# A state-space block, two expert layers and an attention block on one core: the scan stage reordered, and the down products in plain fp32

### What does this kernel compute?

```python
x = x + mamba(layernorm(x))     # in_w, conv of 4 taps, xproj, dt; then the scan over 256 steps:
#   delta = softplus(ts @ dt_w + dt_b)
#   new = exp(A * delta) * state + delta * B * h        (256 channels, 16 states)
#   y   = einsum("bin,bn->bi", new, C) + D * h
x = x + moe(layernorm(x))
x = x + attention(layernorm(x)) # silu(x @ W_uv), squared relu of scores, W_out
x = x + moe(layernorm(x))       # the same expert weights again

def moe(x):                     # 8 experts of 352 columns, the top 2 chosen
    weights = top2(softmax(x @ router_w)), scaled to sum 1
    for e in range(8):
        inter = (x @ w_up[e]) * silu(x @ w_gate[e])
        out = out + w_e[:, None] * (inter @ w_down[e])
```

### What was edited?

- The C rows of the first four states are asked for before the B rows, the third load of the gate weights before both. States 0, 1, 2 and 4 (before: 0 and 1) get their B row from a product on TensorE (`pick`), so four rows instead of six come by DMA.
- The last two low parts of the gate weights are made on GpSimd in the first expert layer instead of in its loop over the states, and the gate products wait for the part that holds their columns. The high parts are copied at other states.
- Softplus: one of its operations moves to ScalarE, and its intermediate values lie in PSUM.
- Routing: four single-source operations on VectorE make the two weighted rows of each token half, and TensorE adds them while transposing; the rows are transposed one block earlier.
- The down product: the inner value is neither copied nor split, and each block is one fp32 product of unsplit weights instead of three fp32r products. The down weights are not split.
- The sum of the weighted shares is kept in PSUM, except at its last step.
- Filler products on TensorE (`warm`) come in other numbers and places.

```diff
 DIAG = (3, 5, 7, 9, 10, 12, 13, 15)
-BY_ROW = [n for n in range(2, NS) if n not in DIAG]
-B_ORDER = [0, 1] + BY_ROW + list(DIAG)
+PICK = (0, 1, 2, 4)
+BY_ROW = [n for n in range(NS) if n not in DIAG and n not in PICK]
+B_ORDER = list(PICK) + BY_ROW + list(DIAG)
 ND_SLOTS = 4
...
 UP_AT = (12, 14)
-GATE_AT = (4, 7)
-GATE_LOW_AT = (4, 7)
+GATE_AT = (2, 4, 7)
 BIAS_AT = 9
...
 PAIRS = NPOST // 2
-LAG = 2
 CLOSE = 3
-WT_AT = ("gate", 3)
-WEIGHTS_AT = 3
+WT_AT = ("up", 0)
+WEIGHTS_AT = 2
 NG = 3
...
 D_BANKS = (2, 0, 1, 5, 3)
-WARM = {"scan": 6, "norm0": 9, "norm1": 1, "norm2": 5}
+WARM = {"scan": 6, "stats": 4, "power": 7, "norm0": 5, "norm1": 1, "norm2": 5}
...
  d_b d_c0 d_c1 d_c2 d_wd d_wr d_wb d_out
- w_zero w_ident w_iota w_io8 w_one w_edge w_row w_cum w_cbias w_A w_gh w_gl w_uh w_ul w_rh w_rl w_vh w_vl w_dh w_dl w_q
- m_st m_ag m_var m_rstd m_xm m_xt m_xc m_ph m_tap m_tapa m_tapp m_h m_pg m_g m_xp m_xe m_dt m_abs m_e m_u m_na m_v m_p m_ln m_delta
- m_dx m_dxp m_brow m_xet m_btok m_dxt m_dxT m_diag m_dbxd m_dh m_dA m_dbx m_scan m_mulp m_mulv m_sum m_y m_yg m_out m_bs
+ w_zero w_ident w_iota w_io8 w_one w_edge w_row w_cum w_cbias w_A w_gh w_gl w_uh w_ul w_rh w_rl w_vh w_vl w_q
+ m_st m_ag m_var m_rstd m_xm m_xt m_xc m_ph m_tap m_tapa m_tapp m_h m_pg m_g m_xp m_xe m_dt m_abs m_e m_neg m_na m_v m_p m_ln m_delta
+ m_dx m_dxp m_t m_brow m_brow2 m_xet m_btok m_dxt m_dxT m_diag m_dbxd m_dh m_dA m_dbx m_scan m_mulp m_mulv m_sum m_y m_yg m_out m_bs
  n_xc n_st n_ag n_var n_rstd n_xm n_xt n_hi n_lo
- r_lg r_sum r_top r_ix r_half r_th r_w2 r_sp r_pw r_w
- f_G f_U f_sg f_in f_ih f_il f_wT f_wt f_rw f_dn f_tm f_ac f_fo f_to f_y
+ r_lg r_sum r_top r_ix r_if r_half r_th r_w2 r_w
+ f_G f_U f_sg f_in f_wT f_wt f_rw f_dn f_tm f_ac f_fo f_to f_y
  a_xt a_pb a_b a_q a_k a_pu a_u a_pv a_v a_sc a_rl a_sq a_av a_ua a_wo a_bs
...
             up_raw = raw_layer.enter_context(nc.sbuf_tensor("up_raw", [P, FW], F32))
-            down = raw_layer.enter_context(nc.sbuf_tensor("down", [P, NP, 2, H], F32))
         gate_lo = sb("gate_lo", [P, FW], F32R)
         up_lo = sb("up_lo", [P, FW], F32R)
-        down_lo = sb("down_lo", [P, NP, 2, H], F32R)
+        down = sb("down", [P, NP, 2, H])
         gate_hi = sb("gate_hi", [P, FW], F32R)
         up_hi = sb("up_hi", [P, FW], F32R)
-        down_hi = sb("down_hi", [P, NP, 2, H], F32R)
         uv_raw = sb("uv_raw", [P, 5 * P])
...
+        def shares_bank():
+
+            return two(bank(4))
+
         def x_bank(c):
...
             sp.dma_start(dtw[:], dt_w).then_inc(s["d_dtw"], 16)
-            for k in range(2):
+            for k in range(3):
                 sp.dma_start(gate_raw[:, quarters[k]], gate_w[:, quarters[k]]).then_inc(s[f"d_gate{k}"], 16)
...
+            c_rows_in(0)
+            first = len(PICK)
             sp.dma_start(b_rows[:].rearrange("p n t -> p (n t)"),
-                         bc[2 * T:(2 + len(BY_ROW)) * T].partition_broadcast(P)).then_inc(s["d_b"], 16)
-            c_rows_in(0)
-            sp.dma_start(gate_raw[:, quarters[2]], gate_w[:, quarters[2]]).then_inc(s["d_gate2"], 16)
+                         bc[first * T:(first + len(BY_ROW)) * T].partition_broadcast(P)).then_inc(s["d_b"], 16)
             for g in (1, 2):
...
             for n in range(NS - 1):
-                if n in GATE_LOW_AT:
-                    gate_low(2 + GATE_LOW_AT.index(n))
                 if n == BIAS_AT:
...
                 norm_pow(0, c)
-            for k in range(1, 4):
-                up_low(k)
-
-            def down_low(j):
-                pool.wait_ge(s["w_dh"], 1)
-                part = slice(j, min(j + 2, NP))
-                nc.gpsimd.tensor_tensor(down_lo[:, part], down[:, part], down_hi[:, part].bitcast(F32),
-                                        ALU.subtract).then_inc(s["w_dl"], 1)
-
-            for j in range(0, NP, 2):
-                down_low(j)
+            up_low(1)
+            gate_low(2)
+            up_low(2)
+            gate_low(3)
+            up_low(3)
+
             weigh(0)
...
             nc.scalar.activation(sp_e[:, 0], sp_e[:, 0], ACT.Exp, scale=-1.0).then_inc(s["m_e"], 1)
+            act.wait_ge(s["m_e"], 1)
+            nc.scalar.activation(sp_u[:, 0], sp_e[:, 0], ACT.Identity, bias=1.0).then_inc(s["m_t"], 1)
             act.wait_ge(s["m_na"], 1)
             nc.scalar.activation(sp_e[:, 1], sp_e[:, 1], ACT.Exp).then_inc(s["m_e"], 1)
+            act.wait_ge(s["m_e"], 2)
+            nc.scalar.activation(sp_u[:, 1], sp_e[:, 1], ACT.Identity, bias=1.0).then_inc(s["m_t"], 1)
             for it in range(IT):
-                act.wait_ge(s["m_e"], it + 1)
                 nc.scalar.activation(delta[:, it], sp_e[:, it], ACT.Ln, bias=1.0).then_inc(s["m_ln"], 1)
-            gate_high(1)
...
             act.wait_ge(s["m_btok"], 1)
-            diagonal(DIAG[0])
             for n in range(NS):
...
                 if n in GATE_AT:
-                    gate_high(2 + GATE_AT.index(n))
+                    gate_high(1 + GATE_AT.index(n))
+                if n == 0:
+                    diagonal(DIAG[0])
                 if n == 1:
-                    act.wait_ge(s["m_dx"], 1)
+                    act.wait_ge(s["m_dxt"], 1)
+                    nc.scalar.copy(dxT.rearrange("p c i -> p (c i)"), bank(4)).then_inc(s["m_dxT"], 1)
                     nc.scalar.copy(bank(6), dx[:].rearrange("p a t -> p (a t)")).then_inc(s["m_dxp"], 1)
-                    act.wait_ge(s["m_dxt"], 1)
-                    nc.scalar.copy(dxT.rearrange("p c i -> p (c i)"), bank(7)).then_inc(s["m_dxT"], 1)
                 if n in DIAG_AT:
...
             nc.scalar.copy(uv_hi[:], uv_raw[:]).then_inc(s["w_vh"], 1)
-            act.wait_ge(s["d_down"], 16)
-            nc.scalar.copy(down_hi[:], down[:]).then_inc(s["w_dh"], 1)
...
-            def inner_high(q, j):
-
-                act.wait_ge(s["f_in"], NP * q + j + 1)
-                nc.scalar.copy(inner_parts[:, 0, j], two(u_bank(j))).then_inc(s["f_ih"], 1)
-
             def weight_rows(q):
...
                         weight_rows(q)
-                    if j >= LAG:
-                        inner_high(q, j - LAG)
-                for j in range(NP - LAG, NP):
-                    inner_high(q, j)
...
             dve.wait_ge(s["m_dt"], IT)
-            nc.vector.tensor_scalar(sp_e[:, 1], bank(7)[:, 0:T], -1.0, None, ALU.mult).then_inc(s["m_u"], 1)
-            dve.wait_ge(s["m_u"], 1)
-            nc.vector.tensor_tensor(sp_e[:, 1], sp_e[:, 1], bank(7)[:, 0:T], ALU.min).then_inc(s["m_na"], 1)
+            z = [bank(6 + it)[:, 0:T] for it in range(IT)]
+            nc.vector.tensor_scalar(sp_e[:, 1], z[1], -1.0, None, ALU.mult).then_inc(s["m_neg"], 1)
+            dve.wait_ge(s["m_neg"], 1)
+            nc.vector.tensor_tensor(sp_e[:, 1], sp_e[:, 1], z[1], ALU.min).then_inc(s["m_na"], 1)
+
+            def over_zero(it):
+                dve.wait_ge(s["m_e"], it + 1)
+                if it:
+                    dve.wait_ge(s["m_na"], 1)
+                nc.vector.scalar_tensor_tensor(out=z[it], in0=z[it], scalar=0.0, in1=sp_e[:, it], op0=ALU.max,
+                                               op1=ALU.add).then_inc(s["m_v"], 1)
+
+            def rounding(it):
+                dve.wait_ge(s["m_t"], it + 1)
+                dve.wait_ge(s["m_v"], it + 1)
+                nc.vector.scalar_tensor_tensor(out=z[it], in0=sp_u[:, it], scalar=-1.0, in1=z[it], op0=ALU.add,
+                                               op1=ALU.subtract).then_inc(s["m_p"], 1)
+
             for it in range(IT):
-                dve.wait_ge(s["m_e"], it + 1)
-                nc.vector.scalar_tensor_tensor(out=sp_p[:, it], in0=bank(6 + it)[:, 0:T], scalar=0.0, in1=sp_e[:, it],
-                                               op0=ALU.max, op1=ALU.add).then_inc(s["m_v"], 1)
-                nc.vector.tensor_scalar(sp_u[:, it], sp_e[:, it], 1.0, -1.0, ALU.add, ALU.add).then_inc(s["m_u"], 1)
-            for it in range(IT):
-                dve.wait_ge(s["m_v"], it + 1)
-                dve.wait_ge(s["m_u"], it + 2)
-                nc.vector.tensor_tensor(sp_p[:, it], sp_u[:, it], sp_p[:, it], ALU.subtract).then_inc(s["m_p"], 1)
+                over_zero(it)
+                rounding(it)
             for it in range(IT):
...
                 dve.wait_ge(s["m_ln"], it + 1)
-                nc.vector.tensor_tensor(delta[:, it], sp_p[:, it], delta[:, it], ALU.subtract).then_inc(s["m_delta"], 1)
+                nc.vector.tensor_tensor(delta[:, it], z[it], delta[:, it], ALU.subtract).then_inc(s["m_delta"], 1)
             dve.wait_ge(s["m_delta"], IT)
...
                     row = two(bank(5))[:, n:n + 1]
+                    inputs = dx[:]
+                elif n in PICK:
+                    dve.wait_ge(s["m_brow2"], 2)
+                    row = two(bank(7))[:, PICK.index(n) - 2:PICK.index(n) - 1]
                     inputs = dx[:]
...
-                    dve.wait_ge(s["m_btok"], 1)
+                    dve.wait_ge(s["m_dxT"], 1)
```

(81 more changed lines are left out.)

### What did one profiled run look like?

One profiled execution on the slowest core, in us unless ns is written; L12 is line 12 of the kernel. 1 busy time (PEld: TensorE's weight loads), 2 busy tenths in 40 slices (PEclk: granted clock), 3 DMA queues, 4 the chain that ended last, 5 costly groups with the idle time before them and its releaser, 6 DMA issues.

```text
span 129.4 us, 2084 instructions; the slowest of 8 cores (121.3 to 129.4 us)
## 1 busy us (share of the span) xinstructions
PE 110.6 (86%) x728; PEld 99.8 (77%) x728; DVE 93.2 (72%) x196; ACT 68.4 (53%) x151; POOL 55.8 (43%) x59
## 2 busy tenths in 40 slices
PE   4898985368999999998589979976999999979962
PEld 4676774257999887898489969965897999979961
DVE  2754397695889980749789879787656569879781
ACT  3047799707999995026376751003701777763000
POOL 5203405029999999399970194003202000083000
PEclk9999997555599999999999999999999999999999
DMA  4550069989999500000028920000000005940001
GB/s 101 140 173 0 10 148 129 142 265 417 294 282 330 231 6 0 5 0 0 0 72 110 309 84 0 0 3 5 0 0 0 0 3 117 245 210 0 5 0 41
DMA packets 4490, 12.54 MB, mean 97 GB/s; under 512 B 782, under 2 KB 2304, under 8 KB 3968
## 3 DMA queue, kind: packets, MB, share of 16 engines
q1 hardware_dynamic: 4336, 12.38, 35.2%
q10 hardware_dynamic: 144, 0.03, 0.1%
HBM read 12.22 MB, written 0.18 MB: 96 GB/s over the span
## 4 chain that ended last, share of the span: by engine, by line
PE 30%; DMA 24%; POOL 15%; DVE 14%; issue 9%; ACT 5%; SPq 2%; DVEq 0%; POOLq 0%
DMA wt_rem<-wt 9%; DMA c_rows<-bc 9%; POOL st L345 9%; PE ps L854 3%; PE ps L852 3%; PE ps L853 3%; POOL gate_lo L305 3%; PE ps L935 2%; PE ps L976 2%; DVE acc L783 2%; DVE ps L759 2%; POOL sg L364 2%; DMA wt<-wt_rows 2%; DMA X<-x 2%; PE ps L859 2%
## 5 line engine op out<-in xcount | busy, mean ns | idle before, releaser
L345 POOL TENSOR_TENSOR st<-st,c_rows 128x512 f32<-128x512 f32 x15 | 18.7, 1287 | 6.9 <-DMA c_rows<-bc 6.9
L686 DVE TENSOR_TENSOR_SCAN st<-dA_space,ps 128x512 f32<-128x512 f32 x15 | 17.7, 1210 | 2.5 <-ACT dA_space L445 1.7
L935 PE MATMUL ps<-st,ident 128*128 128x256 f32 x64 | 17.8, 420 | 1.7 <-POOL st L345 1.6
L759 DVE TENSOR_TENSOR ps<-sg,ps 128x512 f32<-128x512 f32 x22 | 15.3, 695 | 5.4 <-PE ps L981 2.7
L515 ACT CAST inner_parts<-ps 128x512 fp32r<-128x512 f32 x22 | 12.9, 586 | 8.0 <-DVE ps L759 7.9
L364 POOL TENSOR_TENSOR sg<-sg,wt_rem 128x512 f32<-128x512 f32 x6 | 7.6, 1298 | 22.1 <-DMA wt_rem<-wt 22.1
L498 ACT ACTIVATE sg<-ps 128x512 f32<-128x512 f32 x22 | 12.9, 597 | 6.4 <-PE ps L981 6.4
L935 PEld LDWEIGHTS ps<-st,ident 128*128 128x128 f32 x64 | 12.6, 212 | 4.5 <-POOL st L345 3.1
L763 DVE TENSOR_TENSOR inner_parts<-ps,inner_parts 128x512 fp32r<-128x512 f32 x22 | 15.1, 685 | 0.1
L921 PE MATMUL ps<-diag,sp_u 128*128 128x128 f32 x64 | 11.3, 334 | 3.5 <-DVE st L686 2.2
L921 PEld LDWEIGHTS ps<-diag,sp_u 128*128 128x128 f32 x64 | 10.8, 243 | 4.4 <-issue 2.4
(11 more groups left out here) (181 smaller groups left out, 248.3 us busy)
## 6 DMA issues: line engine op xcount, KB each, us to landing
wt_all<-wt SPq DMA_DIRECT2D x2, 1024.0 KB, 8.5
up_raw<-up_w SPq DMA_DIRECT2D x2, 704.0 KB, 17.7
down<-down_w SPq DMA_DIRECT2D x1, 1408.0 KB, 18.9
wt_rem<-wt SPq DMA_DIRECT2D x4, 288.0 KB, 4.4
c_rows<-bc SPq DMA_DIRECT2D x2, 512.0 KB, 13.1
c_rows<-bc SPq DMA_DIRECT2D x1, 1024.0 KB, 15.7
b_rows<-bc SPq DMA_DIRECT2D x1, 768.0 KB, 8.1
gate_raw<-gate_w SPq DMA_DIRECT2D x2, 352.0 KB, 5.8
```

The lines of the kernel that those rows point to most:

```text
L345: nc.gpsimd.tensor_tensor(st[:, n % NST], st[:, n % NST], row, ALU.mult).then_inc(s["m_mulp"], 1)
L686: nc.vector.tensor_tensor_scan(out=out, data0=dA[:, n % NDA].rearrange(flat), data1=bank(2 + n % 4), initial=0.0, op0=ALU.mult, op1=ALU.ad ...
L759: nc.vector.tensor_tensor(two(u_bank(j)), sg[:, j], two(u_bank(j)), ALU.mult).then_inc(s["f_in"], 1)
L935: return nc.tensor.matmul(y_bank(c), ident[:], st[:, n % NST, :, chunk(c)], start=False, stop=n == NS - 1)
```

### What were the times without the change?

| what | us |
|---|---|
| time, median of 3 runs (lowest to highest) | 130.87 (130.4 to 131.02) |
| the profiled execution's own time | 131.17 |
| its span on the slowest core (8 cores: 121.3 to 129.4) | 129.4 |
| PE busy, share of the span | 110.6 (86%) |
| DVE busy | 93.2 (72%) |
| ACT busy | 68.4 (53%) |
| POOL busy | 55.8 (43%) |

### What happened to the run time?

Slower: a run takes 2.8% more time than it did.

The kernel got slower. The changed kernel took 134.34 us (median of 4 runs, 134.15 to 134.57), the kernel before 130.68 (130.4 to 131.02): ratio 1.028, 95% interval 1.0246 to 1.0314. The profiled execution has a span of 132.4 us, 3.0 more than before, and its eight cores lie between 129.6 and 132.4 (before: 121.3 to 129.4, so most cores lost more than the slowest did). In some executions the cores of one die run at a lower granted clock and take longer; no time given here is from one of those.

A forecast was written before the change was run, and what follows sets the result against it. The prediction took the scan stage, where GpSimd's C-row products finish last, and the two TensorE-bound expert layers to set the end; savings of 4.5 + 2.7 + 0.8 + 1.0 = 9.0 us gave 121.9 us, range 119.5 to 125.3.

The forecast's parts named there:

- 2.7 us off the first layer: First expert layer: from 29.0 us to 26.3 us, as lost stalls outweigh 1.7 us of dearer down products.
- loses operations that ran slow beside GpSimd: Routing in the expert layers: counted among the lost stalls behind the first layer's -2.7 us; no size of its own.
- The rival that the forecast named: Expert layers: fp32 down products at 0.86 us each add 19 us, giving about 141 us; chance of slower 0.03.
- the forecast had -0.8: Second expert layer: less to lose than the first, about -0.8 us.
- Down products: Expert layers: fp32 products at 0.43 us each, 22 taking 9.4 us instead of 7.7, +1.7 us of TensorE per layer.
- the forecast's figure: First expert layer: 15.5 + 0.9 + 9.4 and 0.5 of tail, 26.3 us.
- -4.5 for the scan: Scan stage: TensorE's sum ends 4.5 us earlier, with C rows sent first and low parts out of GpSimd's loop.
- -1.0 for the start: Start: added fillers mend part of the first two fp32 products' slowness, 1.02 us each instead of 0.43; -1.0 us.
- near 51: Scan stage: where the forecast put the end of TensorE's sum in the kernel before, in us.
- 46.5: Scan stage: TensorE's sum should end near 46.5 us in the changed kernel.
- 19.5: Scan stage: VectorE's 24.8 us of scans and input products run from about 19.5 us to about 44.5.
- near 21.5: Scan stage: GpSimd can begin near 21.5 us instead of 28.16, and no longer sets the end.

### Why was the prediction wrong?

It forecast 121.9 us (119.5 to 125.3); the kernel took 134.34, slower than before.

**Main cause: one stall of TensorE in the first expert layer, and the half clock after it, about 6.2 us.** The change puts two more low parts of the gate weights on GpSimd in the first expert layer (a low part is the subtraction that splits a quarter of the weights, 1.7 us), and makes the routing weights with a cast and four comparisons whose sources and results lie in SBUF. Three of these five operations each waited for a whole low part: the cast took 1.61 us there and 0.17 in the second layer. TensorE stood idle 3.93 us, and then ran at a granted clock of 0.50 until 67 us, 0.21 us a product instead of 0.12. With the same operations reading or writing PSUM, and GpSimd's order untouched, the kernel took 128.27 us, 6.1 less, and its first layer 27.8 us instead of 34.0. Filler products in the stall, and nothing else, gave 131.31 us and a first layer of 31.3: so of the layer's 6.2 us about 2.7 were the clock and 3.5 the idle time. Those are the figures of the slowest core; three of the eight got their full clock back sooner and took 32.8 us for the layer.

**The step that failed.** The forecast took 2.7 us off the first layer; it grew by 5.0. The forecast said that the routing "loses operations that ran slow beside GpSimd", and took it for shorter. The kernel before had three two-source operations of 1.40, 1.21 and 1.17 us there, each ending as a GpSimd operation ended, and 0.19 in the second layer, where GpSimd was idle. The forecast read these as the price of their form; they were the price of GpSimd's work at that time, and a cast and a comparison from SBUF to SBUF pay it too. From the logits' sum to the finished weights the routing took 4.7 us before and 6.1 after. With GpSimd idle, in the second layer, it took 2.1 and 2.5: the new form is no shorter even there. The diff took the low parts of the down weights away from GpSimd and so would have left one wait of three (with the down products alone changed, only the first operation still waited, 1.40, 0.19 and 0.18 us), but it moved the two gate parts into their place. An estimate from the rows: without these two the three low parts left, 1.7 us each from 52.19 on, would have ended near 57.2, and only the cast would have waited. Keeping the gate parts where they were was not tried by itself. The rival that the forecast named (down products at 0.86 us) was another.

**The transposing was not priced.** Adding the two weighted rows on TensorE takes four fp32 products, 1.04 us; the two transposes before took 0.22. The earlier place adds about 0.4 us of stall, since the weights are not ready. Giving the routing its old form and place, with the low parts held back until it was done, shortened both layers by 1.4 us, from 27.7 and 27.8 us to 26.4. In the second layer this is the whole of the +1.4, where the forecast had -0.8.

**Down products: right in the price.** 0.43 us each, as forecast. Put into the kernel before alone they gave 128.51 us against 130.7, and a first layer of 26.3 us, which is the forecast's figure, reached without the routing change that the forecast counted among its reasons: the old low parts had cost more than the 1.7 us added. In the second layer the forecast's -0.8 was not found. On the slowest core it stayed as it was (26.4 against 26.5), and on the five cores where the router's weights had come in time it grew from 25.8 to 26.4: there the waits that vanished were smaller than the dearer products.

**Scan stage and start: right in kind, too large.** The forecast had -4.5 for the scan and -1.0 for the start; the first layer's products began 3.4 us earlier. The forecast's own reckoning was off to begin with: the old sum was put at "near 51", but its last products began at 51.04 and ended at 52.77, so an end at 46.5 would have been 6.3 less, not 4.5. The sum ended at 49.61. Three things in the traces lie behind that; none was tried by a run of its own.

- The start gained nothing. The first products fell from 2.04 to 1.11 us, but stood behind the fillers and began at 8.73 instead of 7.00, and VectorE's first scan began at 21.01 (before: 20.77), where the forecast had 19.5.
- GpSimd began with the C rows at 25.38, not near 21.5, behind a low part that waited for ScalarE, and from there it had hardly any idle time until 45.25.
- TensorE fell behind at a low clock. Two stretches of the kernel after, and the first of them on a core that kept its clock, from the profile of the kernel with fillers, whose scan stage is the same (length, PE, PEld, DVE, ACT, POOL busy, clock, DMA share, GB/s):

```profile
26.00:34.00 8.00, 7.30 (x24) 6.29 (x25) 6.98 (x8) 8.00 (x22) 8.00 (x8) 0.57 0.99 304
34.00:46.00 12.00, 12.00 (x77) 11.10 (x76) 10.70 (x12) 10.13 (x20) 11.43 (x11) 1.00 0.36 118
...
26.00:34.00 8.00, 6.62 (x40) 5.64 (x39) 8.00 (x10) 8.00 (x22) 8.00 (x8) 1.00 0.98 320
```

At a mean clock of 0.57 TensorE has 24 matmul records in these 8 us, at 1.00 it has 40, and afterwards it had no gap. From the first scan to the end of the sum it took 28.6 us here. In all the profiles with this scan stage, six cores kept a clock of 1.00 through it, and they took 25.9 to 26.3 us; they had begun about 1 us later and still ended their sums sooner (48.1 to 48.6). This compares cores of several executions and is no experiment, but it makes the clock a matter of some 1.5 to 2.6 us in this stage. The kernel before had the low clock there too (0.50 from 26 to 34 us).

**The account.** The change without the contention and with the old routing form gave 125.29 us (the low parts held back by one wait until the routing was done). Add 2 x 1.4 us for the routing form and place, and 6.2 for stall and clock: 125.3 + 2.8 + 6.2 = 134.3, the measured time. The terms are differences between layers of these same runs, so the sum says that the layers explain the times and that nothing else is missing.

### What carries over to other kernels?

Before pricing an operation by its mean, compare its instances where the neighbour engine is busy and where it is idle: 1.61 against 0.17 us for a cast of four numbers says that its cost is a wait. A short chain of small VectorE operations that TensorE waits for did best here with GpSimd quiet, or with an operand in PSUM (27.7 and 27.8 us for the layer instead of 34.0); work that is moved "off" a busy loop has to be looked up where it lands. And price a stall of TensorE twice, as idle time and as the half clock behind it; if the stall must be, fillers in it paid 3 us here.

### What did the runs show of the hardware?

- A chain of dependent VectorE operations lost its turn to GpSimd anew each time: GpSimd's operations stand back to back (55.48, 57.14, 58.76), and three of the five small ones waited for one each.
- Not every small operation paid. In the same chain, beside the same low parts, the search for the two largest logits (MAX8, FIND_INDEX8, from SBUF to SBUF) took 0.15 to 0.17 us an instruction, as in the second layer; the cast behind it took 1.61 instead of 0.17.
- Operands in PSUM freed a cast and a comparison from it altogether (0.17 us, and 0.89 for four, with GpSimd fully busy).
- After a stall of 3.93 us the granted clock fell to 0.50 on all eight cores, after one of 3.23 on seven of eight; behind the stall of 1.80 us of the kernel before it stayed at 1.00 on all eight.
- The same loads landed at different times on cores running the same program: in the kernel before the first product with a C row began at 21.5 us on one core and at 28.6 on another.
- On the chain two fp32 transposes of 128 columns took 0.22 us, four fp32 products of the same shape 1.04: 0.11 and 0.26 us each, a factor of 2.4. The Trainium skill's page "TensorE: Matmul & The Clock Gate", section "Terms", has the transposing mode 4 times faster for fp32; these rows show less.
